# Second expert stage: combine weights spread in the four row quarters of the array, and every fourth low part computed by GpSimd

## The chip, the cores and the metric

The kernel runs on one core of a Trainium2 chip. The metric is the device time of one launch in microseconds (us), as the median of several launches. Inside the core, four engines work from queues of their own and wait for each other only on semaphores: TensorE (PE, the matrix products, with PEld as its loading of weights), VectorE (DVE), ScalarE (ACT) and GpSimd (POOL). SyncE (SP) issues DMAs.

## The reference

Two layers of cross attention, each followed by a mixture of experts, on 32 sequences of 128 tokens with 128 features. The change lies in the last of the four parts, the second mixture, which picks 8 of 64 experts of width 64 for each token. Cut to what matters:

```python
aff = xf @ centroids.T
_, idx = jax.lax.top_k(aff + expert_biases, 8)
w = jax.nn.sigmoid(jnp.take_along_axis(aff, idx, axis=1))
w = w / (jnp.sum(w, axis=-1, keepdims=True) + 1e-08)
cw = jnp.zeros((T, E)).at[jnp.arange(T)[:, None], idx].add(w)
h = jax.nn.silu(jnp.einsum('td,edf->etf', xf, W_up))
y = jnp.einsum('etf,efd->etd', h, W_down)
routed = jnp.einsum('etd,te->td', y, cw)
return silu(xf @ Ws_up) @ Ws_down + routed
```

The kernel computes all 64 experts for every token, and multiplies the hidden values by the combine weight `cw`, which is zero for an expert that was not picked.

## The kernel before

The program runs its stages one after the other: first attention, first experts, second attention (`attention1`, which also makes the router weights of the second mixture) and second experts (`experts1`). No engine of `experts1` starts before `attention1` has ended. There is no scheduler: every engine's order is written out by hand in the loops of `experts1`, and semaphores do the rest.

**Tiles of `experts1`.** The 4096 tokens are taken in `NG` = 8 groups of 512 tokens. The 64 experts of width 64 make `NFT` = 32 tiles of 128 hidden features, two experts in each. A 33rd step (`f` = 32) is the shared expert of 64 features. So there are 256 routed tiles. Values in float32 are split in a high and a low float16 part, and a product is made of three float16 products (high by high, low by high, high by low).

**One tile on each engine.**
- TensorE, `up`: line L1387 spreads the combine weights. The stationary operand is a piece of `sel`, a table of constants of 128 rows (64 rows for the high parts of the 64 experts' weights and 64 for the low parts), the moving operand is `CWT` (the weights, 128 rows by 512 tokens), and the result is the 128x512 tile of weights in a PSUM bank of `psW`. Lines L1396 to L1398 are the three products with `W_up`, into a bank of `psU`.
- ScalarE: `silu` (L1449) takes `psU` to `act_out`, `high` (L1455) rounds `hid` to float16 as `hid_hi`.
- VectorE: `multiply` (L1486) forms `hid` as `psW` times `act_out`, `low` (L1490) forms `hid_lo` as `hid` minus `hid_hi`.
- TensorE, `down`: L1406 to L1408, three products with `W_down` that accumulate in `psO`. It runs `LAG` = 3 tiles behind `up`.

So TensorE has seven products of 512 columns for each routed tile. At the end of a group `f` = 32 does the shared expert: its `up` has stationary operands of 128 rows by 64 columns, and its `down` (L1411) is a product in float32 with 64 rows. Then `copy_sum` (L1461), four transposes (`turn_sum`, L1418) and `add_x` (L1496) finish the group, at places inside the next group's steps. `high` runs one tile behind `silu` in ScalarE's order, and `low` one tile behind `multiply` in VectorE's. `hid`, `hid_hi` and `hid_lo` have four buffers each, `act_out` two, `psW` two banks, `psU` three.

GpSimd has no instruction in `experts1`. In `attention1` the VectorE steps `weights(7)` to `weights(9)` (L1203, L1205, L1207) split the 128x64 combine weights of a sequence in the high and the low part, side by side in `parts`, which TensorE then transposes (L1332) to a part of `CWT`.

Of the kernel before, what the change touches and what calls it, by code (L numbers as in the profile page):

```python
# [5 lines left out]
F16 = mybir.dt.float16  # L6
I32 = mybir.dt.int32
ALU = mybir.AluOpType
# [943 lines left out]


def attention1(nc, g):

# [3 lines left out]
    with ExitStack() as ctx:  # L959
# [80 lines left out]
        def _(dve):  # L1040
# [136 lines left out]
            def weights(part):  # L1177

                def work(h, p):
# [8 lines left out]
                    elif part == 1:  # L1188
                        st(V.reciprocal(sig[:, p, :], sig[:, p, :]))
                    elif part == 2:  # L1190
                        dve.wait_ge(top_steps, 4 * b + 4)
                        st(V.tensor_tensor(ws[:, p, :], sig[:, p, :], mask[:, p, :], ALU.mult))
                    elif part == 3:
                        st(V.tensor_reduce(wsum[:, p, :], ws[:, p, :], AX, ALU.add))
                    elif part == 4:
                        st(V.tensor_scalar(wsum[:, p, :], wsum[:, p, :], 1e-8, None, ALU.add))
                    elif part == 5:
                        st(V.reciprocal(wsum[:, p, :], wsum[:, p, :]))
                    elif part == 6:
                        st(V.tensor_scalar(cw[:, p, :], ws[:, p, :], wsum[:, p, :], None, ALU.mult))  # L1200
                    elif part == 7:
                        wait_free(dve, parts_turned, b, 2)
                        st(V.tensor_copy(parts[:, p, 0:E1], cw[:, p, :]))  # L1203
                    elif part == 8:
                        st(V.tensor_tensor(low[:, p, :], cw[:, p, :], parts[:, p, 0:E1], ALU.subtract))  # L1205
# [131 lines left out]
def experts1(nc, g):  # L1337
# [4 lines left out]
    with ExitStack() as ctx:  # L1342
# [3 lines left out]
        def sem(name):  # L1346
# [12 lines left out]
                                                                            sem("low_ready"), sem("down1_done"))  # L1359
        sum_ready, sum_turned, res_ready, stored = sem("sum_ready"), sem("sum_turned"), sem("res_ready"), sem("stored")  # L1360
        block = ctx.enter_context(nc.Block())
        psW, psU, psO, psR = [g.bank[0], g.bank[1]], [g.bank[2], g.bank[3], g.bank[6]], g.bank[4], g.bank[5]

# [14 lines left out]
        def _(pe):  # L1378
# [3 lines left out]
            def up(i, f):  # L1382
                x_hi, x_lo, weight = (x[:, ds(i * LOTS, LOTS), :].rearrange("p b t -> p (b t)") for x in (g.XT_hi, g.XT_lo, g.CWT))
# [12 lines left out]
                T.matmul(psU[f % 3][0:rows, :], hi, x_hi, start=True, stop=False)  # L1396
                T.matmul(psU[f % 3][0:rows, :], lo, x_hi, start=False, stop=False)  # L1397
                T.matmul(psU[f % 3][0:rows, :], hi, x_lo, start=False, stop=True).then_inc(up_done, 1)  # L1398
# [36 lines left out]
            turn_sum(NG - 1)  # L1435

        @block.scalar
        def _(act):
            def silu(i, f):
                act.wait_ge(up_done, i * NS + f + 1)  # L1440
                if f < NFT:
                    if not (first(i) and f < 2):
                        act.wait_ge(hid_ready, i * NFT + f - 1)
                    to, rows = act_out[:, f % 2, :], P
                else:
                    if not first(i):
                        act.wait_ge(down_done, i * NS)
                    to, rows = shared_out[:, :], F1
                nc.scalar.activation(to, psU[f % 3][0:rows, :], ACT.Silu, scale=1 / (X_SCALE * W_SCALE)).then_inc(silu_ready, 1)  # L1449

# [28 lines left out]
        def _(dve):  # L1479
            V = nc.vector  # L1480

            def multiply(i, f):
                dve.wait_ge(silu_ready, i * NS + f + 1)
                if not (first(i) and f < 4):
                    dve.wait_ge(low_ready, i * NFT + f - 3)
                V.tensor_tensor(hid[:, f % 4, :], psW[f % 2][:, :], act_out[:, f % 2, :], ALU.mult).then_inc(hid_ready, 1)  # L1486

# [28 lines left out]
def program(nc, d, out):  # L1516
# [6 lines left out]
    with ExitStack() as ctx:  # L1523
# [14 lines left out]
        with ExitStack() as late:  # L1538
# [23 lines left out]
            g.CWT = sb2("CWT", [P, NB, P], F16)  # L1562
            g.sel = sb2("sel", [P, NFT * P], F16)
            attention1(nc, g)
# [51 lines left out]
```

## Time and profile before

| what | us |
|---|---|
| median of 3 runs | 1359.12 |
| lowest and highest run | 1358.32, 1360.16 |
| profiled execution: span from the first to the last instruction | 1356.7 |
| `experts1` in the profile, from its first product (942.7) to its last addition (1353.9) | 411.2 |

The trace gives the profiled execution by its span alone. The span lies 2.4 us below the median, and the runs differ by 1.8 us among themselves.

How the views are read. A row of the timeline gives the start in us, the duration in us, the engine, the line, the operation, what it writes and reads, and in brackets how long the engine had been idle before it and what ended that. The duration of a product runs from its start to its last result, so it is longer than the distance to the start of the next one; how densely products follow each other is read from the starts. "128*64" behind a product is the size of its stationary operand, rows by columns. A row of the view by windows gives the stretch, its length, busy time and count of instructions for PE, PEld, DVE, ACT and POOL, then the granted clock of TensorE (1.00 is 2.4 GHz, 0.50 is 1.2 GHz), the DMA share and GB/s. A row of the view by lines gives the shape and count, then busy us in total and mean ns of one, and the idle time of the engine before such instructions with what ended it.

### The profile page before, as it was taken

The page shows a single profiled execution, that of the slowest core. Times are in us where ns is not written, and L with a number is a line of the kernel's source. Part 1 is how long each engine was busy: PE and PEld are TensorE (multiplying, and loading weights), DVE is VectorE, ACT ScalarE, POOL GpSimd, SP SyncE. Part 2 cuts the span into 40 slices and gives each one's busy share as a digit, 9 for nine tenths or more (in the row PEclk, how much of TensorE's full clock was granted, in tenths as well). Part 3 has the DMA queues.
Part 4 walks back from the last instruction along what each step waited for, and adds up shares of the span by engine and source line. Part 5 has one row for each costly group of instructions (what it writes and reads, how often), then busy time and mean ns, then how long its engine had stood idle before and what let it go on. Part 6 is the DMA issues. An engine that isn't in the chain of part 4 may idle for free. (4 is left out here: it accounts for less than half of the span.)

```text
span 1356.7 us, 31930 instructions
## 1 busy us (share of the span) xinstructions
PE 1179.6 (87%) x6576; PEld 718.0 (53%) x6577; DVE 1056.1 (78%) x3477; ACT 817.5 (60%) x1901; POOL 454.6 (34%) x661
## 2 busy tenths in 40 slices
PE   3899898999985299999995777777999999999998
PEld 1566666666664166666663655554444444444443
DVE  3789889988886466666664999998888888888886
ACT  2888888888884143434332433444777777777775
POOL 3567787777776200000003866662000000000000
PEclk9999555555555699999997555555999999999999
DMA  6111111111100111111112111110000000000000
GB/s 167 36 40 44 34 46 46 33 43 46 33 11 26 43 36 39 35 37 37 37 37 76 51 40 43 39 43 7 1 9 1 8 8 0 8 8 0 8 8 8
DMA packets 57789, 42.99 MB, mean 32 GB/s; under 512 B 7761, under 2 KB 54801, under 8 KB 57617
## 3 DMA queue, kind: packets, MB, share of 16 engines
q1 hardware_dynamic: 53248, 33.05, 8.8%
q0 software_dynamic: 4352, 8.92, 2.1%
q10 hardware_dynamic: 144, 0.52, 0.1%
q8 instruction: 17, 0.28, 0.1%
q14 instruction: 28, 0.22, 0.1%
HBM read 30.86 MB, written 11.60 MB: 31 GB/s over the span
## 5 line engine op out<-in xcount | busy, mean ns | idle before, releaser
L1486 DVE TENSOR_TENSOR hid<-psum,act_out 128x512 f32<-128x512 f32 x256 | 177.0, 691 | 68.9 <-ACT act_out L1449 68.9
L1449 ACT ACTIVATE act_out<-psum 128x512 f32<-128x512 f32 x256 | 152.9, 597 | 108.6 <-PE psum L1398 102.8
L1490 DVE TENSOR_TENSOR hid_lo<-hid,hid_hi 128x512 f16<-128x512 f32 x256 | 174.6, 682 | 5.1 <-ACT hid_hi L1455 5.1
L1016 POOL DMA_INDIRECT got<-ys,idx x64 | 67.2, 1049 | 302.7 <-DVE idx L1047 283.6
L1455 ACT ACTIVATE hid_hi<-hid 128x512 f16<-128x512 f32 x256 | 159.1, 621 | 0.0
L849 ACT ACTIVATE xtT<-psum 128x128 f32<-128x128 f32 x72 | 20.0, 278 | 175.2 <-PE psum L874 175.2
L942 DVE TENSOR_TENSOR hid<-y,z 128x512 f32<-128x512 f32 x72 | 49.8, 692 | 72.4 <-ACT y L855 72.4
L1387 PE MATMUL psum<-CWT,sel 128*128 (+1 forms) x256 | 97.6, 381 | 1.1 <-PEq L959 0.6
L1406 PE MATMUL psum<-hid_hi,W_hi 128*128 128x512 f16 x256 | 97.1, 379 | 0.5 <-DVE hid_lo L1490 0.5
L1396 PE MATMUL psum<-XT_hi,W_hi 128*128 (+1 forms) x256 | 97.5, 381 | 0.0
L1397 PE MATMUL psum<-XT_hi,W_lo 128*128 (+1 forms) x256 | 97.5, 381 | 0.0
L1398 PE MATMUL psum<-XT_lo,W_hi 128*128 (+1 forms) x256 | 97.3, 380 | 0.0
L1407 PE MATMUL psum<-hid_hi,W_lo 128*128 128x512 f16 x256 | 97.0, 379 | 0.0
L1408 PE MATMUL psum<-hid_lo,W_hi 128*128 128x512 f16 x256 | 97.0, 379 | 0.0
L389 DVE TENSOR_REDUCE mx<-psum 128x4 f32<-128x480 f32 x128 | 80.6, 650 | 20.7 <-PE psum L664 20.0
L586 ACT ACTIVATE e<-psum,e_scale 120x512 f32<-120x512 f32 x128 | 88.8, 694 | 11.2 <-PE psum L677 10.2
L899 PEld LDWEIGHTS psum<-w_down,hT 128*128 128x128 f32 x576 | 75.5, 191 | 35.5 <-issue 35.5
L677 PE MATMUL psum<-q2T,kT 32*120 32x128 f16 x512 | 84.3, 319 | 9.5 <-ACT q2T L576 9.1
L882 PE MATMUL psum<-w_up,xtT 128*128 x144 | 81.6, 649 | 12.2 <-DVE z L935 9.8
L586 ACT ACTIVATE e_hi<-psum,e_scale 120x512 f16<-120x512 f32 x128 | 89.2, 697 | 0.0
L292 POOL DMA_INDIRECT xs<-sent,slot x64 | 78.6, 1228 | 21.7 <-issue 19.8
L677 PEld LDWEIGHTS psum<-q2T,kT 32*120 32x120 f16 x512 | 60.2, 205 | 35.2 <-issue 22.7
(252 smaller groups left out, 3037.1 us busy)
## 6 DMA issues: line engine op xcount, KB each, us to landing
xt<-xs SPq DMA_DIRECT2D x72, 64.0 KB, 1.8
ys<-yt SPq DMA_DIRECT2D x72, 64.0 KB, 1.5
w_up<-in_w_up SPq DMA_DIRECT2D x32, 128.0 KB
b_row<-in_b_row SPq DMA_DIRECT2D x32, 128.0 KB, 3.4
stage<-in_w SPq DMA_DIRECT2D x32, 128.0 KB, 2.1
X<-in_x SPq DMA_DIRECT2D x4, 512.0 KB, 7.0
w_down<-in_w_down SPq DMA_DIRECT2D x32, 64.0 KB
out_x<-res SPq DMA_DIRECT2D x8, 256.0 KB, 2.3
```

Source lines behind the costliest of these rows:

```text
L586: last = A.activation(to, psT[j % 2][0:NK, :], ACT.Exp, bias=e_scale[0:NK, :], scale=float(HD) ** -0.5 / SPLIT ** 2)
L677: last = T.matmul(psT[j % 2][0:NK, P * k:P * k + P], kT[rows, p, P * k:P * k + NK], q2T[rows, p, P * k:P * k + P], start=True, stop=True)
L1387: T.matmul(psW[f % 2][:, :], g.sel[:, P * f:P * f + P], weight, start=True, stop=True)
L1396: T.matmul(psU[f % 3][0:rows, :], hi, x_hi, start=True, stop=False)
L1397: T.matmul(psU[f % 3][0:rows, :], lo, x_hi, start=False, stop=False)
L1398: T.matmul(psU[f % 3][0:rows, :], hi, x_lo, start=False, stop=True).then_inc(up_done, 1)
L1406: T.matmul(psO[:, :], g.W1_hi[:, at:at + P], hid_hi[:, f % 4, :], start=f == 0, stop=False)
L1407: T.matmul(psO[:, :], g.W1_lo[:, at:at + P], hid_hi[:, f % 4, :], start=False, stop=False)
L1449: nc.scalar.activation(to, psU[f % 3][0:rows, :], ACT.Silu, scale=1 / (X_SCALE * W_SCALE)).then_inc(silu_ready, 1)
L1455: nc.scalar.activation(hid_hi[:, f % 4, :], hid[:, f % 4, :], ACT.Copy).then_inc(high_ready, 1)
L1486: V.tensor_tensor(hid[:, f % 4, :], psW[f % 2][:, :], act_out[:, f % 2, :], ALU.mult).then_inc(hid_ready, 1)
L1490: V.tensor_tensor(hid_lo[:, f % 4, :], hid[:, f % 4, :], hid_hi[:, f % 4, :], ALU.subtract).then_inc(low_ready, 1)
```

## The change

- **Layout.** The columns of `parts`, and so the rows of `CWT`, stand in another order: four blocks of 32 rows. Block k holds the high and low parts of the experts that tiles k, k + 4, k + 8 and so on need. `sel` shrinks to 8 pieces of 128 columns. L1203, L1205 and L1207 now read and write with strides to make that order.
- **Spread.** One call of `spread` serves four tiles: four products, each with 32 rows of `sel` as stationary operand and 32 rows of the weights as moving operand, in the four row quarters of the array, each into a PSUM bank of its own (`psW` has four banks now). `spread(i, a)` stands on TensorE behind `up` and `down` of the step f = 4a, and waits for `hid_ready`, since tile 4a - 1 must have been multiplied before its banks are written again. VectorE's `multiply` of a tile 4a waits for `spread_done`.
- **Copy.** A new GpSimd program copies the group's 128x512 weights from `CWT` to `weight`, once for each group, after the spreads of the group before are done. The first spread of a group waits for that copy.
- **Low parts.** GpSimd, not VectorE, computes `hid_lo` of the tiles f = 3, 7, 11 and so on (8 in a group, 64 in all), in its own order between the copies. `down` of those tiles, and the `multiply` that reuses the buffer, wait for `pool_low_ready`.
- **Banks.** `psU` has two banks, not three; the shared expert's `up` goes to the bank of the transposes (`psR`).

```diff
@@ weights, in attention1
-                        st(V.tensor_copy(parts[:, p, 0:E1], cw[:, p, :]))
+                        st(V.tensor_copy(split_columns(parts[:, p, :], 0), by_group(cw[:, p, :])))
...
-                        V.tensor_scalar(parts[:, p, E1:2 * E1], low[:, p, :], 2048.0, None, ALU.mult).then_inc(parts_ready, 1)
+                        V.tensor_scalar(split_columns(parts[:, p, :], 1), by_group(low[:, p, :]), 2048.0, None, ALU.mult).then_inc(parts_ready, 1)
@@ experts1, TensorE
-                if f < NFT:
-                    if not (first(i) and f < 2):
-                        pe.wait_ge(hid_ready, i * NFT + f - 1)
-                    T.matmul(psW[f % 2][:, :], g.sel[:, P * f:P * f + P], weight, start=True, stop=True)
-                if not (first(i) and f < 3):
-                    wait_apart(g, pe, silu_ready, i * NS + f - 2)
+                if f == NFT:
+                    if not first(i):
+                        wait_apart(g, pe, res_ready, i)
+                elif not (first(i) and f < 2):
+                    wait_apart(g, pe, silu_ready, i * NS + f - (1 if f >= 2 else 2))
+                to = psU[f % 2] if f < NFT else psR
...
+            def spread(i, a):
+
+                if a == 0:
+                    pe.wait_ge(weights_ready, i + 1)
+                if not (first(i) and a == 0):
+                    pe.wait_ge(hid_ready, i * NFT + 4 * a)
+                for k in range(4):
+                    rows = slice(32 * k, 32 * k + 32)
+                    last = T.matmul(psW[k][:, :], g.sel[rows, P * a:P * a + P], weight[rows, :], start=True, stop=True)
+                last.then_inc(spread_done, 1)
...
-                    pe.wait_ge(low_ready, i * NFT + f + 1)
+                    if f % 4 == 3:
+                        pe.wait_ge(pool_low_ready, i * (NFT // 4) + f // 4 + 1)
+                    else:
+                        pe.wait_ge(low_ready, i * (NFT // 4 * 3) + f // 4 * 3 + f % 4 + 1)
...
+                    if f % 4 == 0 and f < NFT:
+                        spread(i, f // 4)
@@ experts1, GpSimd
+        @block.gpsimd
+        def _(pool):
+            def group(i):
+                if not first(i):
+                    pool.wait_ge(spread_done, i * (NFT // 4))
+                nc.gpsimd.tensor_copy(weight[:, :], g.CWT[:, ds(i * LOTS, LOTS), :].rearrange("p b t -> p (b t)")).then_inc(weights_ready, 1)
+                for f in range(3, NFT, 4):
+                    pool.wait_ge(high_ready, i * NFT + f + 1)
+                    nc.gpsimd.tensor_tensor(hid_lo[:, f % 4, :], hid[:, f % 4, :], hid_hi[:, f % 4, :], ALU.subtract).then_inc(pool_low_ready, 1)
+            group(0)
+            with pool.Fori(1, NG) as i:
+                group(i)
@@ experts1, VectorE
+                if f % 4 == 0:
+                    dve.wait_ge(spread_done, i * (NFT // 4) + f // 4 + 1)
...
-                    if f >= 1:
+                    if f >= 1 and f % 4:
                         low(i, f - 1)
```

How the order moves. TensorE in the middle of a group, one whole tile of the kernel before (the first row is the spread, the three next products are `up`, the last three `down`; a register row carries a wait's value):

```order
L1387 MATMUL psum<-CWT,sel 128x512 [waits hid1_ready]
L72 REGISTER_ALU
L1396 MATMUL psum<-XT_hi,W_hi 128x512 [waits silu_ready]
L1397 MATMUL psum<-XT_hi,W_lo 128x512
L1398 MATMUL psum<-XT_lo,W_hi 128x512
L1406 MATMUL psum<-hid_hi,W_hi 128x512 [waits low_ready]
L1407 MATMUL psum<-hid_hi,W_lo 128x512
L1408 MATMUL psum<-hid_lo,W_hi 128x512
```

The same engine after the change, at the step f = 8 of a group:

```order
L1408 MATMUL psum<-XT_hi,W_hi 128x512 [waits silu_ready]
L1409 MATMUL psum<-XT_hi,W_lo 128x512
L1410 MATMUL psum<-XT_lo,W_hi 128x512
L1430 REGISTER_ALU
L1432 MATMUL psum<-hid_hi,W_hi 128x512 [waits low_ready]
L1433 MATMUL psum<-hid_hi,W_lo 128x512
L1434 MATMUL psum<-hid_lo,W_hi 128x512
L1417 REGISTER_ALU
L1420 MATMUL psum<-weight,sel 128x512 [waits hid1_ready]
L1420 MATMUL psum<-weight,sel 128x512 x3
```

The spread has moved from the head of every tile to the end of every fourth, four products in a row, and the three steps between have six products each.

TensorE after the change at the head of a group (f = 0, then `down` of the group before at f = 30, then the first spread):

```order
L1410 MATMUL psum<-XT_lo,W_hi 128x512
L1430 ISA
L1432 MATMUL psum<-hid_hi,W_hi 128x512 [waits low_ready]
L1433 MATMUL psum<-hid_hi,W_lo 128x512
L1434 MATMUL psum<-hid_lo,W_hi 128x512
L1415 REGISTER_ALU
L1417 REGISTER_ALU [waits weights_ready]
L1420 MATMUL psum<-weight,sel 128x512 [waits hid1_ready]
```

The first spread of a group has gained a wait for GpSimd's copy, and everything behind it on TensorE stands behind that wait.

GpSimd after the change at the head of a group; the last row's operation follows seven times more, and then the next group's copy. Before, GpSimd has no row here:

```order
L1470 ISA [waits spread_done]
L1470 COPY weight<-CWT 128x512
L1472 ISA
L1473 TENSOR_TENSOR hid_lo<-hid,hid_hi 128x512 [waits high_ready]
L1472 REGISTER_ALU
```

So the copy for a group stands behind the low part of the last tile (f = 31) of the group before.

## Rows read from the trace of the kernel before

**Rows 1.** Page, part 4: lines on the chain that ended last.

```profile
PE psum L1396 4%; PE psum L1397 4%; PE psum L1398 4%; PE psum L1387 4%; PE psum L1406 4%; PE psum L1407 4%; PE psum L1408 4%; PE psum L1411 1%; PE psum L1418 0%; DVE hid_lo L1490 0%; DVE hid L1486 0%; DVE res L1496 0%; ACT hid_hi L1455 0%; ACT act_out L1449 0%; ACT sumT L1461 0%
```

**Rows 2.** View by windows, the whole of experts1.

```profile
942.70:1353.90 411.20, 408.71 (x1864) 182.03 (x1864) 334.75 (x522) 295.99 (x530) 0.00 (x0) 1.00 0.02 5
```

**Rows 3.** View by lines over experts1: VectorE and ScalarE.

```profile
L1486 DVE TENSOR_TENSOR hid<-psum,act_out 128x512 f32<-128x512 f32 x256 | 177.0, 691 | 68.9 <-ACT act_out L1449 68.9
L1490 DVE TENSOR_TENSOR hid_lo<-hid,hid_hi 128x512 f16<-128x512 f32 x256 | 174.6, 682 | 5.1 <-ACT hid_hi L1455 5.1
L1455 ACT ACTIVATE hid_hi<-hid 128x512 f16<-128x512 f32 x256 | 159.1, 621 | 0.0
L1449 ACT ACTIVATE act_out<-psum 128x512 f32<-128x512 f32 x256 | 152.9, 597 | 108.6 <-PE psum L1398 102.8 <-DVE hid L1486 5.8
```

**Rows 4.** Timeline of TensorE: the spreads of two neighbouring tiles.

```profile
1209.14 0.38 PE L1387 MATMUL psum<-CWT,sel 128*128 x1
...
1210.66 0.38 PE L1387 MATMUL psum<-CWT,sel 128*128 x1
```

**Rows 5.** Timeline of TensorE at a group's end: tile 31, then the shared expert.

```profile
1193.30 0.38 PE L1396 MATMUL psum<-XT_hi,W_hi 128*128 x1
...
1194.38 0.38 PE L1408 MATMUL psum<-hid_lo,W_hi 128*128 128x512 f16 x1
1194.68 0.40 PE L1396 MATMUL psum<-XT_hi,ws_hi 128*64 x1
1194.92 0.38 PE L1397 MATMUL psum<-XT_hi,ws_lo 128*64 x1
1195.14 0.38 PE L1398 MATMUL psum<-XT_lo,ws_hi 128*64 x1
1195.45 0.39 PE L1406 MATMUL psum<-hid_hi,W_hi 128*128 128x512 f16 x1
1195.68 0.38 PE L1407 MATMUL psum<-hid_hi,W_lo 128*128 128x512 f16 x1
```

**Rows 6.** Timeline of ScalarE there: `high` of tile 31.

```profile
1196.05 0.62 ACT L1455 ACTIVATE hid_hi<-hid 128x512 f16<-128x512 f32 x1
```

**Rows 7.** First attention: products of two row quarters (timeline), granted clock (windows).

```profile
212.57 0.21 PE L677 MATMUL psum<-q2T,kT 32*120 32x128 f16 x1
212.60 0.21 PE L664 MATMUL psum<-kT,qT 24*128 24x120 f16 x1
212.63 0.21 PE L677 MATMUL psum<-q2T,kT 32*120 32x128 f16 x1
...
212.00:213.00 1.00, 0.90 (x13) 0.54 (x12) 1.00 (x5) 0.68 (x2) 0.92 (x3) 1.00 0.00 0
```

**Rows 8.** GpSimd by lines, whole span: a subtraction, a fill.

```profile
L256 POOL TENSOR_TENSOR e_lo<-e,e_hi 120x512 f16<-120x512 f32 x64 | 73.9, 1155 | 13.5 <-ACT e_hi L586 13.5
...
L119 POOL MEMSET vaug<- 128x576 f16 x1 | 0.6, 582 | 0.0
```

**Rows 9.** Timeline in first attention: GpSimd's subtraction with ScalarE and VectorE beside it.

```profile
114.23 0.68 ACT L586 ACTIVATE e_hi<-psum,e_scale 120x512 f16<-120x512 f32 x1
...
114.99 1.16 POOL L256 TENSOR_TENSOR e_lo<-e,e_hi 120x512 f16<-120x512 f32 x1 [0.34 <-ACT e_hi L586]
115.12 0.27 DVE L426 TENSOR_TENSOR X<-psum,X 128x128 f32 x1
...
123.76 1.14 POOL L256 TENSOR_TENSOR e_lo<-e,e_hi 120x512 f16<-120x512 f32 x1
124.00 0.93 DVE L352 SCALAR_TENSOR_TENSOR nmr<-mv,rstd 128x3 f32<-128x3 f32 x1 [1.09 <-POOL rstd L242]
```

**Rows 10.** VectorE by lines from 600 to 950 us: splitting the combine weights.

```profile
L1205 DVE TENSOR_TENSOR low<-cw,parts 128x64 f32<-128x64 f32 x32 | 6.8, 213 | 0.0
...
L1207 DVE TENSOR_SCALAR parts<-low 128x64 f16<-128x64 f32 x32 | 6.1, 191 | 0.0
```

**Rows 11.** Timeline at the end of the program: the last tile's low part.

```profile
1349.14 0.69 DVE L1490 TENSOR_TENSOR hid_lo<-hid,hid_hi 128x512 f16<-128x512 f32 x1 [0.64 <-ACT hid_hi L1455]
```

More of the change, by code:

```diff
@@ L951, in _, with by_group, split_columns @@
             pipeline(dve, [(2, multiply), (1, add_bias), (3, down_bias)], NT, 6)
+def by_group(x):
+    return x.rearrange("p (a g w) -> p a g w", a=NFT // 4, g=4)
+def split_columns(x, part):
+    return x.rearrange("p (g a w l) -> p a g w l", g=4, a=NFT // 4, l=2)[:, :, :, :, part]
 def attention1(nc, g):
@@ L1360, in experts1 @@
         sum_ready, sum_turned, res_ready, stored = sem("sum_ready"), sem("sum_turned"), sem("res_ready"), sem("stored")
+        spread_done, pool_low_ready = sem("spread_done"), sem("pool_low_ready")
+        weight, weights_ready = sb("weight", [P, N], F16), sem("weights_ready")
         block = ctx.enter_context(nc.Block())
-        psW, psU, psO, psR = [g.bank[0], g.bank[1]], [g.bank[2], g.bank[3], g.bank[6]], g.bank[4], g.bank[5]
+        psW, psU, psO, psR = [g.bank[0], g.bank[1], g.bank[2], g.bank[3]], [g.bank[4], g.bank[5]], g.bank[6], g.bank[7]
         def first(i):
@@ L1382, in up @@
             def up(i, f):
-                x_hi, x_lo, weight = (x[:, ds(i * LOTS, LOTS), :].rearrange("p b t -> p (b t)") for x in (g.XT_hi, g.XT_lo, g.CWT))
-                if f < NFT:
-                    if not (first(i) and f < 2):
-                        pe.wait_ge(hid_ready, i * NFT + f - 1)
-                    T.matmul(psW[f % 2][:, :], g.sel[:, P * f:P * f + P], weight, start=True, stop=True)
-                if not (first(i) and f < 3):
-                    wait_apart(g, pe, silu_ready, i * NS + f - 2)
+                x_hi, x_lo = (x[:, ds(i * LOTS, LOTS), :].rearrange("p b t -> p (b t)") for x in (g.XT_hi, g.XT_lo))
+                if f == NFT:
[4 more added lines that the diff above has]
+                to = psU[f % 2] if f < NFT else psR
                 if f < NFT:
@@ L1395, in up @@
                     hi, lo, rows = ws_hi[:, :], ws_lo[:, :], F1
-                T.matmul(psU[f % 3][0:rows, :], hi, x_hi, start=True, stop=False)
-                T.matmul(psU[f % 3][0:rows, :], lo, x_hi, start=False, stop=False)
-                T.matmul(psU[f % 3][0:rows, :], hi, x_lo, start=False, stop=True).then_inc(up_done, 1)
+                T.matmul(to[0:rows, :], hi, x_hi, start=True, stop=False)
+                T.matmul(to[0:rows, :], lo, x_hi, start=False, stop=False)
+                T.matmul(to[0:rows, :], hi, x_lo, start=False, stop=True).then_inc(up_done, 1)
+            def spread(i, a):
[7 more added lines that the diff above has]
+                last.then_inc(spread_done, 1)
             def down(i, f):
@@ L1443, in silu @@
                         act.wait_ge(hid_ready, i * NFT + f - 1)
-                    to, rows = act_out[:, f % 2, :], P
+                    to, of, rows = act_out[:, f % 2, :], psU[f % 2], P
                 else:
@@ L1447, in silu @@
                         act.wait_ge(down_done, i * NS)
-                    to, rows = shared_out[:, :], F1
-                nc.scalar.activation(to, psU[f % 3][0:rows, :], ACT.Silu, scale=1 / (X_SCALE * W_SCALE)).then_inc(silu_ready, 1)
+                    to, of, rows = shared_out[:, :], psR, F1
+                nc.scalar.activation(to, of[0:rows, :], ACT.Silu, scale=1 / (X_SCALE * W_SCALE)).then_inc(silu_ready, 1)
             def high(i, f):
@@ L1483, in multiply @@
                 dve.wait_ge(silu_ready, i * NS + f + 1)
+                if f % 4 == 0:
+                    dve.wait_ge(spread_done, i * (NFT // 4) + f // 4 + 1)
                 if not (first(i) and f < 4):
-                    dve.wait_ge(low_ready, i * NFT + f - 3)
-                V.tensor_tensor(hid[:, f % 4, :], psW[f % 2][:, :], act_out[:, f % 2, :], ALU.mult).then_inc(hid_ready, 1)
+                    if f % 4 == 3:
+                        dve.wait_ge(pool_low_ready, i * (NFT // 4) + f // 4)
+                    else:
+                        dve.wait_ge(low_ready, i * (NFT // 4 * 3) + f // 4 * 3 + f % 4 - 2)
+                V.tensor_tensor(hid[:, f % 4, :], psW[f % 4][:, :], act_out[:, f % 2, :], ALU.mult).then_inc(hid_ready, 1)
             def low(i, f):
@@ L1562, in program @@
             g.CWT = sb2("CWT", [P, NB, P], F16)
-            g.sel = sb2("sel", [P, NFT * P], F16)
+            g.sel = sb2("sel", [P, NFT // 4 * P], F16)
             attention1(nc, g)
@@ L1584 @@
     c[:, C_J:C_J + NT] = np.arange(NT)
-    sel = np.zeros((P, NFT * P), np.float16)
-    spread = np.arange(E1)[:, None] == np.arange(NFT * P) // F1
-    sel[:E1], sel[E1:] = spread * H_SCALE, spread * H_SCALE / 2048
+    r, m = np.arange(P)[:, None] % 32, np.arange(NFT // 4 * P)[None, :]
+    sel = ((r // 4 == m // P) & (r // 2 % 2 == m % P // F1)) * np.where(r % 2, H_SCALE / 2048, H_SCALE)
+    sel = sel.astype(np.float16)
     d = {
```

2 lines of the change are left out of this document (1 added, 1 removed).

## The prediction

> **What bounds the kernel now.** I read the chain that ended last first. In the second experts it names TensorE's lines and next to nothing else: the seven products of a tile with about 4% of the span each [rows 1]. The windows say the same of the whole stage: of 411.2 us TensorE is busy 408.7, at a granted clock of 1.00, that is 2.4 GHz, and GpSimd does nothing [rows 2]. A busy TensorE need not be at its peak, so I read starts instead: from one tile's spread to the next tile's are 1.52 us, seven products, 0.217 us each [rows 4]. The engine issues them without a gap. The others have room: per tile VectorE needs 0.691 + 0.682 = 1.37 us, ScalarE 0.621 + 0.597 = 1.22 us, and ScalarE's idle time is ended by the last product of `up`, VectorE's by ScalarE [rows 3]. So an edit of this stage is worth what it does to TensorE's row of starts, as long as 1.37 us of VectorE per tile stays below what TensorE then needs.
>
> **The spread: four products in four quarters.** Removed are 256 products of 128 rows, four per four tiles, 4 x 0.217 = 0.869 us. Added are 64 calls of four products of 32 rows. The trace has no such call with 512 columns; its nearest rows are products of 24 and 32 rows in the first attention, at the same clock of 1.00. There products of two different row quarters start alternately, 0.03 us apart, though each runs 0.21 us [rows 7]: two in one quarter lie 0.06 us apart, and another quarter's fits between them for nothing. So quarters run at the same time, and a start costs 0.03 us. I take it that four do as two do: 0.217 + 3 x 0.03 = 0.31 us.
>
> To this comes the change of the array's shape, once in and once out. The stage shows such a change where the shared expert's 64 columns come: 0.30 and 0.24 us between starts going in, 0.31 and 0.23 coming back, instead of four times 0.217 [rows 5]; together 0.21 us. That is a change of columns, not of rows; I take it as the nearest row, at the same clock, on the same neighbours. A call then costs 0.31 + 0.21 = 0.52 us, and saves 0.35. Over 64 calls: **-22.5 us**. Ends: no cost for the change of shape, 0.31 us, -35.8; each change waits for the whole tail of a product, 0.38 - 0.217 = 0.16 us [rows 4], 0.63 us a call, -15.3.
>
> By the Trainium skill's page "TensorEngine Tiling (Array Packing)", section "Key Properties", a change of tiling mode drains TensorE. Read to the letter that is the tail of 0.16 us twice, which is the dear end above; the rows of this stage show 0.21 us for a pair of changes, not 0.32, so I keep 0.21. By the letter the sum below would end at about 1352.5.
>
> **The copy at the head of a group.** This is the change's price. GpSimd's order puts the copy for the next group behind its low part of tile 31, and TensorE's first spread of a group waits for the copy. I lay it on the times of before, leaving out L1387. `high` of tile 31 ends at 1196.05 + 0.62 = 1196.67 [rows 6]; nothing that the change removes stands between that tile's `up` and it [rows 5]. GpSimd starts 0.08 us after ScalarE ends (114.23 + 0.68 to 114.99) [rows 9], the low part takes 1.155, the time of the same operation on 120 rows [rows 8]: 1197.9. The copy is not in the trace. Its bounds: a fill, which reads nothing, at 512 of 576 columns of 0.582 us, 0.52; the subtraction, which reads two, 1.155 [rows 8]. It reads one input, and I take 0.65, nearer the fill. With 0.05 for the semaphore TensorE may spread at 1198.6. TensorE itself comes there with three products of `down` (two more behind 1195.68, so 1196.11 [rows 5]), then six (`up` of f = 0, `down` of f = 30), 1.30, and 0.1 for the shape: 1197.5. It stands 1.1 us, and everything on its queue stands with it. Seven such boundaries (the first group's copy has no low part before it, and three products to hide behind): **+7.7 us**; by the bounds of the copy 6.7 to 11.2.
>
> **The low parts.** VectorE loses a quarter of its subtractions, 64 x 0.68 us, which nobody waits for: at nothing. What it still does per four tiles, 4 x 0.691 + 3 x 0.682 = 4.8 us, lies below TensorE's 24 x 0.217 + 0.52 = 5.7. On GpSimd a low part takes 1.155 instead of 0.68. Cover: from the end of `up` of the next tile, `high` ends after a tail of 0.16, a step, 0.60 and 0.62, about 1.4 us [rows 3, 4]; with 0.08 + 1.155 + 0.05 the low part is there after 2.7. TensorE asks for it after four triples and a spread, 4 x 0.65 + 0.52 = 3.1 us. 0.4 us are left, so nothing. At the program's end there is no cover: instead of 0.69 us behind `high` [rows 11] it is 0.08 + 1.155, **+0.5 us**.
>
> **New waits and banks.** `spread` waits for the `multiply` of the tile before: `silu` and `multiply` after the tail are 0.16 + 0.60 + 0.69 and two steps, 1.5 us, while TensorE has three triples, 1.95 us, to do. `multiply` of a tile 4a gets its weights after one triple and the spread, 0.65 + 0.52 + 0.16 = 1.3 us, instead of 0.8; that delays one `multiply` in four by half a microsecond, just where VectorE has no `low` to do. `psU` with two banks asks for a `silu` two tiles back, done 0.8 us after a tile that lies 1.95 us back. All at nothing; the cover is TensorE's own work.
>
> **The second attention.** The three splitting operations, 64 columns each, get strides. L1207 took 0.191 us, the subtraction of as many columns 0.213 [rows 10]; if strides bring it there, 32 x 0.022 = **+0.7 us**, at most twice that. `sel` is a quarter as large and loaded long before its reader: nothing.
>
> **Sum.** -22.5 + 7.7 + 0.5 + 0.7 = -13.6 us, made against the profiled span: 1356.7 to 1343.1. That span lies 2.4 us below the median of 1359.1, and the same offset gives 1345.5. Bounds together: -35.8 with the cheap copy (and TensorE 0.1 us earlier at each boundary, 7.4) is -27 or 1332; the dear ends of both are -15.3 + 11.2 + 1.2 = -3, or 1356.
>
> **The rivals.** (a) *The quarters do not run side by side with 512 columns and four result banks.* For it: the trace shows two quarters, and only 128 columns. Against: nothing in those rows says that two is the end. If the four ran one after the other, a call would cost 4 x 0.217 + 0.21 = 1.08 us, 64 x 0.21 = +13.4, and with 8.9 for boundary, end and strides the time is 1381, slower. It decides from a call of 0.73 us: above that the saving of 64 calls is below 8.9 us. (b) *Only two run at a time*: 2 x 0.217 + 0.06 + 0.21 = 0.70 us, saves 10.6, loses 8.9: 1357.5, no change. (c) *GpSimd and VectorE block each other.* The trace shows an operation of VectorE on 3 columns that takes 0.93 us and ends 0.03 us after GpSimd's subtraction, while another with an input in PSUM takes 0.27 us for 128 columns beside one [rows 9]. `low` has both inputs in SBUF, as that slow one has. A GpSimd low part held up by a whole `low` of 0.68 us comes 0.28 us after TensorE wants it: 64 x 0.28 = 18 us, 1363. It decides from a delay of 0.4 us. Against: the `low` before it in VectorE's order starts a `silu` earlier, and the next one waits for the next tile's `high`, at least 1.3 us later. (d) *The change of shape costs nothing* with weights loaded ahead: 1332. The Trainium skill's page "TensorE: Matmul & The Clock Gate", section "Measured speedup vs the span model", gives 3.07 times for four row tiles with 512 columns; by that a call is an estimated 0.28 us and the time about 1331.
>
> **How the numbers follow.** The forecast, 1345.5 (its own range 1335 to 1356), gets 0.68; (a) 0.10, (b) 0.06, (c) 0.06, (d) 0.10. About 0.2%, 2.7 us, is what a measurement of this kernel can tell from no change. Faster by more: the forecast and (d), with 0.01 off for the dear ends and the lighter half of (c) on, 0.80. Slower by more: (a) and the heavier half of (c), 0.13. Within: (b) and that 0.01, 0.07. The range of eight in ten is 1331 to 1358: it takes in the forecast, (b) and most of (d).
>
> **What would show it.** Right: the four products of a spread start within about 0.1 us, the call takes about 0.5 us of TensorE's starts, TensorE waits about 1.1 us for `weight` at seven boundaries and nowhere else, and the stage is about 14 us shorter. Wrong: starts of the four 0.2 us apart (a), in pairs (b), idle time of TensorE ended by GpSimd's `hid_lo` (c), or a copy far from 0.65 us. A clock below 1.00 in the stage would break every term.

## The result, and the profile after

The changed kernel takes 1340.84 us (median of 4 runs, 1339.77 to 1341.34) against 1359.38 us before (median of 4): the ratio is 0.9862, with a 95% interval of 0.9849 to 0.9876. That is 18.5 us less; 13.6 were forecast. The profiled execution spans 1337.9 us (1356.7 before) and lies 2.9 us below the median of its runs.

Where the 18.8 us between the two profiled spans went: from the first product of `experts1` to its last addition it is 411.1 us before (942.75 to 1353.84, just inside the window of [rows 2]) and 394.1 after (940.99 to 1335.03), so 17.0 us came out of the stage that was changed, and 1.8 us ahead of it.

View by windows, all of `experts1` after the change (columns as in [rows 2]):

```profile
940.95:1335.05 394.10, 383.75 (x1864) 157.70 (x1864) 291.89 (x458) 296.58 (x530) 78.49 (x72) 0.99 0.02 5
```

TensorE issues as many products as before and is busy 25 us less. Now it also stands idle for 10.4 us of the stage (2.5 before), which answers [rows 2]. What it waits for is in the view of the waits, TensorE only, from 940 us on (total us, times, longest; the rows left out are single waits of 1.3 us or less):

```profile
PE psum L1420 <- POOL weight L1470: 7.1, 7, 1.0
...
PE psum L1432 <- POOL hid_lo L1473: 1.0, 1, 1.0
...
```

Seven times it waits 1.0 us for GpSimd's copy, once for GpSimd's low part, at the program's end. Between the seven group heads this view shows no further gap; the starts show two small ones, which come below. The chain on the page has changed from TensorE's seven lines [rows 1] to this:

```profile
issue 21%; POOL 5%; PE 3%; DVE 0%; POOLq 0%; ACT 0%; ACTq 0%
POOL hid_lo L1473 4%; PE psum L1408 0%; PE psum L1410 0%; PE psum L1409 0%; PE psum L1432 0%; PE psum L1433 0%; PE psum L1434 0%; POOL weight L1470 0%; PE psum L1420 0%; DVE hid L1532 0%; DVE hid_lo L1536 0%; POOLq L1472 0%; ACT act_out L1490 0%; PE psum L1437 0%; DVE res L1542 0%
```

This chain is not to be read as "GpSimd is the bound". It comes to the copy, goes back along GpSimd's own queue, and from there on counts time in which GpSimd stood with nothing to do ("issue 21%", and the engines' shares add up to 8% only). The waits and TensorE's starts tell what the chain here does not.

**One spread.** Timeline of TensorE after the change, a spread in the middle of a group; the four products of the call stand in one row (x4), and the rows of PEld are the loads of their weights:

```profile
1176.88 0.38 PE L1434 MATMUL psum<-hid_lo,W_hi 128*128 128x512 f16 x1
1177.19 0.10 PEld L1420 LDWEIGHTS psum<-weight,sel 32*128 32x128 f16 x4 [0.42 <-issue]
1177.19 0.39 PE L1420 MATMUL psum<-weight,sel 32*128 32x512 f16 x4
1177.52 0.10 PEld L1408 LDWEIGHTS psum<-XT_hi,W_hi 128*128 128x128 f16 x1 [0.23 <-issue]
1177.52 0.39 PE L1408 MATMUL psum<-XT_hi,W_hi 128*128 x1
1177.53 0.10 PEld L1409 LDWEIGHTS psum<-XT_hi,W_lo 128*128 128x128 f16 x1
1177.75 0.38 PE L1409 MATMUL psum<-XT_hi,W_lo 128*128 x1
```

All four products lie within 0.39 us, while one alone takes 0.384 (median of L1420's 256): they start within 0.01 us of each other. From L1434 to L1409 are 0.87 us. Without the call there would be two starts of 0.216, so the call costs 0.44 us (0.433 as the median of the trace's unrounded starts), in place of four spreads of 0.217 [rows 4]. The starts go 0.31 (into the other shape), 0.33 (out of it, one stream included), 0.23. Inside the stream a product's weights are loaded ahead (1177.53 for the product at 1177.75); those of the spread are loaded only as it starts, at 1177.19, and so are L1408's behind it, at 1177.52.

**The head of a group.** Timeline after the change, TensorE, ScalarE and GpSimd; [rows 5, 6] are the same place before:

```profile
1182.88 0.62 ACT L1496 ACTIVATE hid_hi<-hid 128x512 f16<-128x512 f32 x1
1183.57 1.16 POOL L1473 TENSOR_TENSOR hid_lo<-hid,hid_hi 128x512 f16<-128x512 f32 x1 [4.57 <-ACT hid_hi L1496]
1184.02 0.38 PE L1434 MATMUL psum<-hid_lo,W_hi 128*128 128x512 f16 x1
1184.66 0.61 POOL L1470 COPY weight<-CWT 128x512 f16 x1
1185.41 0.40 PE L1420 MATMUL psum<-weight,sel 32*128 32x512 f16 x4 [1.02 <-POOL weight L1470]
```

ScalarE's `high` of tile 31, GpSimd's low part of it, then the copy, then the spread: 1.39 us between TensorE's last `down` and the spread, where a change of shape alone takes 0.31. That is 1.08 us of standing still, seven times.

### The profile page after: what moved, and what is told of

It reads as the page before. It is cut to its first block and busy times, and to the rows that moved or that the text cites. A ratio compares the mean times of both kernels' runs of the same rounds, so it can differ in the third digit from the quotient of the medians.

```text
span 1337.9 us, 32065 instructions
## 1 busy us (share of the span) xinstructions
PE 1156.3 (86%) x6576; PEld 696.1 (52%) x6577; DVE 1014.4 (76%) x3413; ACT 818.2 (61%) x1901; POOL 532.8 (40%) x733
## 5 line engine op out<-in xcount | busy, mean ns | idle before, releaser
L1473 POOL TENSOR_TENSOR hid_lo<-hid,hid_hi 128x512 f16<-128x512 f32 x64 | 74.0, 1157 | 311.6 <-ACT hid_hi L1496 311.6
L1536 DVE TENSOR_TENSOR hid_lo<-hid,hid_hi 128x512 f16<-128x512 f32 x192 | 130.8, 681 | 0.0
L1408 PE MATMUL psum<-XT_hi,W_hi 128*128 (+1 forms) x256 | 98.5, 385 | 0.6 <-PEq L969 0.6
L1409 PE MATMUL psum<-XT_hi,W_lo 128*128 (+1 forms) x256 | 97.8, 382 | 0.0
L1434 PE MATMUL psum<-hid_lo,W_hi 128*128 128x512 f16 x256 | 97.0, 379 | 0.0
L256 POOL TENSOR_TENSOR e_lo<-e,e_hi 120x512 f16<-120x512 f32 x64 | 73.8, 1154 | 13.3 <-ACT e_hi L586 13.3
```

The lines of the kernel that those rows point to most:

```text
L1408: T.matmul(to[0:rows, :], hi, x_hi, start=True, stop=False)
L1409: T.matmul(to[0:rows, :], lo, x_hi, start=False, stop=False)
L1434: T.matmul(psO[:, :], g.W1_hi[:, at:at + P], hid_lo[:, f % 4, :], start=False, stop=False).then_inc(down_done, 1)
L1473: nc.gpsimd.tensor_tensor(hid_lo[:, f % 4, :], hid[:, f % 4, :], hid_hi[:, f % 4, :], ALU.subtract).then_inc(pool_low_ready, 1)
L1536: V.tensor_tensor(hid_lo[:, f % 4, :], hid[:, f % 4, :], hid_hi[:, f % 4, :], ALU.subtract).then_inc(low_ready, 1)
```

## The experiments

Experiments 3, 4, 5 and 8 were run once. Where a kernel has several runs they lie within 2.6 us of each other; the effects of these four are 13 us and more.

**1. All low parts on VectorE again**, and only the copy on GpSimd. This leaves the spread, and takes away what the copy stood behind.

```diff
-                for f in range(3, NFT, 4):
-                    pool.wait_ge(high_ready, i * NFT + f + 1)
-                    nc.gpsimd.tensor_tensor(hid_lo[:, f % 4, :], hid[:, f % 4, :], hid_hi[:, f % 4, :], ALU.subtract).then_inc(pool_low_ready, 1)
...
-                    if f >= 1 and f % 4:
+                    if f >= 1:
                         low(i, f - 1)
```

> All low parts by VectorE again, the four-quarter spread and GpSimd's copy stay. Theory: the 1.09 us that TensorE waits at each of seven group heads is GpSimd's low part of tile 31 standing before the copy; without it the copy is done before TensorE asks, so 7 x 1.09 us go, and about 0.5 to 1 at the end of the program: 1332 to 1333 us against 1340.8. Rival: VectorE needs GpSimd's help once TensorE takes 1.4 us a tile (VectorE 1.37), and the low parts come late: 1340 or more, with TensorE's idle time ended by VectorE's low part.

Measured: 1331.35 us (4 runs, 1330.6 to 1332.58), ratio to the kernel before 0.9798 (0.9782 to 0.9814), 9.5 us below the changed kernel. Timeline around a group's head, GpSimd's copy and TensorE's last `down` and first spread:

```profile
1173.55 0.61 POOL L1467 COPY weight<-CWT 128x512 f16 x1 [46.98 <-PE psum L1420]
1179.78 0.38 PE L1431 MATMUL psum<-hid_lo,W_hi 128*128 128x512 f16 x1
1180.09 0.40 PE L1420 MATMUL psum<-weight,sel 32*128 32x512 f16 x4
```

The copy is done 5.9 us before it is wanted, and the head's call starts after 0.31 us like any other. The view by lines shows that VectorE carries the whole load:

```profile
L1523 DVE TENSOR_TENSOR hid<-psum,act_out 128x512 f32<-128x512 f32 x256 | 177.0, 691 | 43.4 <-PE psum L1420 21.2 <-ACT act_out L1484 17.2 <-issue 0.4
L1527 DVE TENSOR_TENSOR hid_lo<-hid,hid_hi 128x512 f16<-128x512 f32 x256 | 174.6, 682 | 5.1 <-ACT hid_hi L1490 5.1
```

With 256 low parts it still idles 43 us of the stage. So the move of low parts to GpSimd bought nothing in the changed kernel and cost 9.5 us. Of these 7 x 1.08 = 7.6 us are the heads and 0.5 the end of the program; another 0.6 is the call at f = 8 (below), which costs at most 0.48 us here and 0.56 in the changed kernel. Together that is 8.7 us, and by 8.7 us (394.05 to 385.31) the profiled stage is shorter; the rest of the 9.5 lies between medians of four runs. This is the fastest kernel of the study.

**2. The copy in front of the low part of tile 31**, the low parts left on GpSimd: the same wait removed by order alone.

```diff
+            def copy(i):
+                nc.gpsimd.tensor_copy(weight[:, :], ...).then_inc(weights_ready, 1)
...
                 for f in range(3, NFT, 4):
+                    if f == NFT - 1 and not last:
+                        pool.wait_ge(spread_done, i * (NFT // 4) + NFT // 4)
+                        copy(i + 1)
                     pool.wait_ge(high_ready, i * NFT + f + 1)
```

> GpSimd keeps its low parts, but copies the next group's weights after the last spread of a group (f = 28) and before the low part of tile 31. Theory: only the order in GpSimd's queue costs the 1.09 us; TensorE's wait at the group heads goes, 1333 us, within 1 us of the kernel with all low parts on VectorE. Rival: the wait is that of the copy itself or of the loop's branch on GpSimd: the wait stays above 0.5 us a group, 1337 or more.

Measured: 1332.84 us (4 runs, 1332.4 to 1334.12), ratio to before 0.981 (0.9793 to 0.9826). In the view of TensorE's waits the copy is gone, and of GpSimd only the end of the program is left:

```profile
PE psum L1432 <- POOL hid_lo L1476: 1.0, 1, 1.0
```

Timeline of the same kernel: the copy starts more than 5 us ahead of the spread that reads it.

```profile
1175.43 0.61 POOL L1468 COPY weight<-CWT 128x512 f16 x1
...
1180.81 0.39 PE L1420 MATMUL psum<-weight,sel 32*128 32x512 f16 x4
```

The seven waits came from the place of the copy in GpSimd's order, and from nothing else about the copy. Taking them away gives 8.0 us.

**3. All four products of a spread in one quarter.** The weights of three of every four tiles are then those of other experts; the instructions and their sizes are the same.

```diff
-                    rows = slice(32 * k, 32 * k + 32)
+                    rows = slice(0, 32)
```

> All four products of a spread read rows 0 to 31, the same quarter of the array (so the weights of three tiles in four are wrong). Theory: what saves is that the four quarters run side by side; in one quarter the four starts lie 0.216 us apart, a call costs about 1.08 us instead of 0.43, and 64 x 0.65 = 41 us are lost: about 1382, slower than the kernel before. Rival: a product of 32 rows is shorter by itself, or it is the place at the end of every fourth step that saves: about 1341.

Measured: 1383.14 us, one run. Timeline of TensorE, one call:

```profile
1178.88 0.38 PE L1434 MATMUL psum<-hid_lo,W_hi 128*128 128x512 f16 x1
1179.19 1.03 PE L1420 MATMUL psum<-weight,sel 32*128 32x512 f16 x4
1180.16 0.39 PE L1408 MATMUL psum<-XT_hi,W_hi 128*128 x1
```

The four now take 1.03 us instead of 0.39. Each waits for the stream of the one before, (1.03 - 0.38) / 3 = 0.217. From L1434 to L1408 are 1.28 us, less one start of 0.216 is 1.06 us for the call, and 0.01 more at the next start. That is rival (a) made to happen, at 1381 by its working and 1383 measured. So the gain of the change is that the quarters run at once. Fewer rows in the array earn nothing by themselves.

**4. Only two quarters** (0, 1, 0, 1), with the weights of half the tiles those of other experts.

```diff
-                    rows = slice(32 * k, 32 * k + 32)
+                    rows = slice(32 * (k % 2), 32 * (k % 2) + 32)
```

> The four products of a spread use the quarters 0, 1, 0, 1 (the weights of half the tiles are wrong). Theory: products of one quarter follow 0.216 us apart, different quarters run side by side, so a call costs 0.217 + 0.216 + 0.21 = 0.65 us: 14 us more, 1355, which is what the prediction's rival of two at a time would have given. Rival: what counts is the number of starts in a quarter that is still busy, and the order 0, 1, 0, 1 blocks more: up to 0.86 us a call, 1368.

Measured: 1353.82 us, one run. Timeline of TensorE, one call:

```profile
1179.88 0.38 PE L1434 MATMUL psum<-hid_lo,W_hi 128*128 128x512 f16 x1
1180.19 0.60 PE L1420 MATMUL psum<-weight,sel 32*128 32x512 f16 x4
1180.73 0.39 PE L1408 MATMUL psum<-XT_hi,W_hi 128*128 x1
```

Read as in experiment 3: two streams in a row, 0.60 us in all, and 0.85 - 0.216 + 0.01 = 0.64 us for the call. Rival (b) put it at 0.70 and the time at 1357.5.

**5. Each spread issued twice**: eight products instead of four, the second set writing the same values into the same banks. This separates what a set costs by its stream from what a call costs by its change of shape.

```diff
-                for k in range(4):
+                for k in (0, 1, 2, 3, 0, 1, 2, 3):
```

> Every spread issues its four products twice, in the order of quarters 0 to 3 and again 0 to 3. Theory: of a call's 0.43 us the stream of 512 columns is 0.217 and the change of the array's shape 0.21, once in and once out; the second set adds only its stream, so a call costs 0.65 us: 64 x 0.22 = 14 us more, 1355. Rival: the 0.21 belongs to each set of products (their weights, their banks): 64 x 0.43 = 27 us more, 1368.

Measured: 1354.42 us, one run. Timeline of TensorE, one call of eight products:

```profile
1180.30 0.38 PE L1434 MATMUL psum<-hid_lo,W_hi 128*128 128x512 f16 x1
1180.62 0.61 PE L1420 MATMUL psum<-weight,sel 32*128 32x512 f16 x8
1181.16 0.39 PE L1408 MATMUL psum<-XT_hi,W_hi 128*128 x1
```

Eight products take 0.61 us where four take 0.39: the second set adds 0.22, one stream. Over 64 calls that is 14 us; measured are 13.6. So of a call of 0.433 us, 0.217 is the stream of four products side by side, and the other 0.21 is paid once per call.

**6. `sel` loaded at its old size of 1 MB**, three quarters of it unread.

```diff
-            g.sel = sb2("sel", [P, NFT // 4 * P], F16)
+            g.sel = sb2("sel", [P, NFT * P], F16)
```

> The table sel is loaded at its old size, 1 MB instead of 256 KB; only its first quarter is read. Theory: the large load stood beside the first gathers of the second attention, whose first landing came 1.6 us later before the change; so about 1.5 us come back: 1342.3 against 1340.8, and the first addition of a gathered tile about 1.5 us later in the trace. Rival: that difference between the two traces is chance from one execution to the next: no change, 1340.8.

Measured: 1342.32 us (4 runs, 1341.79 to 1342.68), 1.5 us above the changed kernel. In the changed kernel the view of the transfers has the load of `sel` so (size, us from issue to landing):

```profile
sel<-in_sel SPq DMA_DIRECT2D x1, 256.0 KB, 2.6
```

and its timeline the first gather of the second attention and the first addition that uses one:

```profile
729.55 0.99 POOL L1026 DMA_INDIRECT got<-ys,idx  x1 [271.43 <-DVE idx L1057]
733.37 0.74 DVE L1069 SCALAR_TENSOR_TENSOR X<-got,gate,X 128x128 f32<-128x128 f32 x2 [4.27 <-DMA got<-ys,idx]
```

With `sel` at 1 MB, transfers and then timeline:

```profile
sel<-in_sel SPq DMA_DIRECT2D x1, 1024.0 KB, 5.2
```

The same two places of the timeline with that load:

```profile
729.93 0.99 POOL L1026 DMA_INDIRECT got<-ys,idx  x1 [271.86 <-DVE idx L1057]
735.44 0.74 DVE L1069 SCALAR_TENSOR_TENSOR X<-got,gate,X 128x128 f32<-128x128 f32 x2 [5.96 <-DMA got<-ys,idx]
```

From the first gather to the first use are 3.82 us with the small load and 5.51 with the large one (5.38 in the kernel before). All profiles of this document agree: 3.8 to 4.0 us in the seven kernels with the small load, 5.3 to 5.5 in the three with the large one. The load of a table that nobody wants for another 200 us stood beside the one gather that everybody waits for.

**7. The kernel before, with every fourth low part on GpSimd** and nothing else changed. The added loop is the one of the change, without the copy.

```diff
+                for f in range(3, NFT, 4):
+                    pool.wait_ge(high_ready, i * NFT + f + 1)
+                    nc.gpsimd.tensor_tensor(hid_lo[:, f % 4, :], hid[:, f % 4, :], hid_hi[:, f % 4, :], ALU.subtract).then_inc(pool_low_ready, 1)
...
-                    if f >= 1:
+                    if f >= 1 and f % 4:
                         low(i, f - 1)
```

> The kernel before with one part of the change alone: every fourth low part by GpSimd. Theory: VectorE's low parts are covered by TensorE's own products, so this is worth nothing, and costs some 0.5 us at the program's end, where the last low part is waited for: 1359.1 to 1360. Rival: VectorE's 1.37 us of work per tile held TensorE up somewhere: below 1357.

Measured: 1359.97 us (11 runs, 1358.6 to 1361.16) against 1359.18 (15 runs), ratio 1.0006 (0.9996 to 1.0015). That part of the change is worth nothing on its own either: 44 us of VectorE's work less (64 x 0.682), and no time gained, because VectorE was not what TensorE waited for.

**8. GpSimd's low part computed twice**, the second time after the first has ended. This measures the cover that the prediction put at 0.4 us.

```diff
+                    nc.gpsimd.tensor_tensor(hid_lo[:, f % 4, :], hid[:, f % 4, :], hid_hi[:, f % 4, :], ALU.subtract).then_inc(once, 1)
+                    pool.wait_ge(once, i * (NFT // 4) + f // 4 + 1)
                     nc.gpsimd.tensor_tensor(hid_lo[:, f % 4, :], hid[:, f % 4, :], hid_hi[:, f % 4, :], ALU.subtract).then_inc(pool_low_ready, 1)
```

> After the change, with GpSimd's subtraction done twice for each of its tiles, one behind the other, and the second one telling that it is ready. Theory: by the prediction's step a low part on GpSimd is there 0.4 us before TensorE asks; another 1.2 us makes it 0.8 us late, at 64 tiles 51 us: 1385 to 1395, and TensorE's idle time ends with GpSimd's low part. Rival: the low parts of GpSimd are covered by far more than 0.4 us: below 1350.

Measured: 1398.45 us, one run, 57.6 us above the changed kernel and 3 us above the upper end expected. The waits of TensorE in that kernel:

```profile
PE psum L1432 <- POOL hid_lo L1475: 35.8, 57, 2.2
PE psum L1420 <- POOL weight L1470: 15.7, 7, 2.2
```

Its timeline: GpSimd's second subtraction (the first ends at 1181.92), what VectorE does beside it, and the `down` that waits:

```profile
1182.00 1.16 POOL L1475 TENSOR_TENSOR hid_lo<-hid,hid_hi 128x512 f16<-128x512 f32 x1
1182.02 0.69 DVE L1534 TENSOR_TENSOR hid<-psum,act_out 128x512 f32<-128x512 f32 x1 [0.56 <-ACT act_out L1492]
1182.63 1.08 DVE L1538 TENSOR_TENSOR hid_lo<-hid,hid_hi 128x512 f16<-128x512 f32 x1
1183.21 0.39 PE L1432 MATMUL psum<-hid_hi,W_hi 128*128 128x512 f16 x1 [0.66 <-POOL hid_lo L1475]
```

In the changed kernel a low part in the middle of a group ends 0.47 us (0.44 to 0.48) before the `down` that reads it starts:

```profile
1129.07 1.16 POOL L1473 TENSOR_TENSOR hid_lo<-hid,hid_hi 128x512 f16<-128x512 f32 x1 [4.46 <-ACT hid_hi L1496]
...
1130.70 0.38 PE L1432 MATMUL psum<-hid_hi,W_hi 128*128 128x512 f16 x1
```

1129.07 + 1.16 = 1130.23. With 0.05 us for the semaphore (1182.00 + 1.16 to 1183.21) the cover is 0.42 us, and it is so in 49 of the 64; the first of a group has 0.9 between the two, thanks to the transposes, and the last of a group and of the program none. The extra step is 1.16 and a gap of 0.08, so a regular low part should come 1.24 - 0.42 = 0.82 us late, and does: 0.66 of idle time and the tail of 0.16, which the profile counts as busy. 49 x 0.82 + 7 x 0.39 + 8 x 1.24 is 53 us of the 57.6.

The other 5 us are TensorE's clock. From the first spread behind a head to the second are 6.31 us, here as in the changed kernel, but 7.95 behind three of the seven heads: 3 x 1.64 = 4.9 us. View by windows of this kernel, behind one of the three; the other two have 0.51 as well:

```profile
998.50:1002.00 3.50, 3.50 (x12) 1.19 (x9) 1.60 (x3) 1.11 (x2) 0.00 (x0) 0.51 0.00 0
```

Just before each fall TensorE had stood 2.2 us for the copy. It stands as long at the other four heads, where the clock keeps 1.00, and the waits of 1.0 us in the changed kernel were followed by no fall. So a long wait can cost more than its length; why at three heads and not at all was not tried.

That run shows more. `low` on VectorE, 0.68 us in the changed kernel, takes 1.08 us where it overlaps GpSimd's subtraction, and ends 0.55 us after it; `multiply`, which has one input in PSUM, keeps its 0.69 beside the same instruction. By the Trainium skill's page "SBUF — State Buffer", section "SBUF: two separate sides", a VectorE instruction with two SBUF inputs and a GpSimd instruction that reads SBUF exclude each other, and the one that starts first holds the other off for its whole length. The trace agrees for the one order it has, GpSimd first (56 times), but for 0.13 us of `low`'s 0.68, which had run when GpSimd ended. In the changed kernel no `low` is longer than 0.683 us, and none overlaps a subtraction of GpSimd.

A spread that reads `CWT` directly, without GpSimd's copy, was not tried.

## Why the prediction was right, and where its terms were off

Forecast and result, in us of the profiled span; what stands on the right is worked out below from the rows above:

| term | predicted | measured |
|---|---|---|
| 64 spread calls | -22.5 | -27.9 |
| seven group heads | +7.7 | +7.6 |
| the last low part | +0.5 | +0.5 |
| new waits and banks | 0 | +2.1 |
| TensorE's clock at the stage's start | 0 | about +0.6 |
| `experts1` together | -14.3 | -17.1 (profiles: -17.0) |
| strides in the second attention | +0.7 | +0.2 |
| `sel` load | 0 | -1.6 |
| ahead of the first gather of the second attention | 0 | -0.4 |
| sum | -13.6 | -18.9 (spans: -18.8) |

The -0.4 ahead of the first gather can't be told from scatter: over the ten profiles here that gather starts anywhere from 729.5 to 731.4 us.

**What bounds the kernel: right.** Every term above was read off TensorE's starts and appears there. Experiment 7 is the other side of it: 44 us off VectorE gave nothing.

**The spread: mechanism right, one summand too dear.** The step that was off is "four do as two do: 0.217 + 3 x 0.03". The 0.03 came from products of the first attention [rows 7]. I had read their distance as the price of a start in another quarter; the four products here start within 0.01 us altogether, so a start costs about 0.003. The other summand, 0.21 for a pair of shape changes, was taken from a change of columns [rows 5] and carried over exactly: 0.31 + 0.33 + 0.23 - 3 x 0.217 = 0.22, and experiment 5 finds it independently as what remains of the call when the stream is known. That a change of rows would cost the same stood in no row of before; here the guess was lucky. 0.217 + 0.21 + 0.01 = 0.44 instead of 0.52, and 64 x 0.08 = 5 us is as much as the whole distance between forecast and result. That it is just as much is luck too: the other misses, +2.7 us (waits and clock) and -2.6 us (heads, strides, `sel` and gather), cancel. The Trainium skill's page "TensorE: Matmul & The Clock Gate", section "Measured speedup vs the span model", puts a tile's start at some 4 ns, and the trace agrees (three starts in 0.01 us). Its 3.07 times for such a pack is not what a stream of other products sees: four spreads of 0.217 against a call of 0.433 are 2.0 times, because of the shape changes. So rival (d) was right on the starts and wrong on the shape: its weights loaded ahead are not what the trace shows, where the spread's are loaded only as it starts (1177.19). Whether that late load is the price of the change or only goes with it, no run separates. By the letter of the Trainium skill's page "TensorEngine Tiling (Array Packing)", section "Key Properties", a change of tiling mode would drain the array. Here one costs 0.1 us, less than the tail of 0.16 by which the profile lets a product outlast its stream.

**The heads: right.** All three durations held: the subtraction 1.157 for 1.155, the copy 0.609 for 0.65 (rightly put near the fill of [rows 8]), TensorE standing 1.08 for 1.1. Experiments 1 and 2 remove the wait in two ways and get 9.5 and 8.0 us back. The prediction put the worth of the low parts on GpSimd at nothing, rightly, and did not go on to ask what they cost: they are what puts the copy behind 1.2 us of other work.

**The low parts: right.** Cover 0.42 us for 0.4 (experiment 8), nothing in the stage, 0.5 us at the end, where TensorE's last wait for a low part is 1.0 us and was 0.5. Rival (c) did not happen, for the reason given: VectorE's `low` runs earlier or later than GpSimd's. Its mechanism is real, as experiment 8 shows, at 0.4 us where the two do meet.

**"All at nothing" for the new waits: wrong by 2.1 us.** Two covers were lost. First, `down` of a group's tile 0 writes `psO`, and so waits for `copy_sum` of the group before. Timeline after the change, ScalarE's copy and TensorE's `up` and `down` at f = 3:

```profile
1188.94 0.60 ACT L1502 ACTIVATE sumT<-psum 128x512 f32<-128x512 f32 x1
1189.28 0.38 PE L1410 MATMUL psum<-XT_lo,W_hi 128*128 x1
1189.67 0.39 PE L1432 MATMUL psum<-hid_hi,W_hi 128*128 128x512 f16 x1
```

The copy ends at 1189.54, and `down` starts 0.39 us after the product before it, not 0.216. Before, a spread of 0.217 stood between the shared expert's product and that `down`, and covered this; it is gone from there. 0.17 us, at all seven heads. That a removed product may have been the cover of a wait was not asked. Second, at f = 8 VectorE has `add_x` in its row. VectorE there, and TensorE:

```profile
1196.56 0.68 DVE L1542 TENSOR_TENSOR res<-psum,X 128x512 f32<-128x512 f32 x1
1197.16 0.68 DVE L1532 TENSOR_TENSOR hid<-psum,act_out 128x512 f32<-128x512 f32 x1
...
1197.46 0.38 PE L1434 MATMUL psum<-hid_lo,W_hi 128*128 128x512 f16 x1
1197.90 0.40 PE L1420 MATMUL psum<-weight,sel 32*128 32x512 f16 x4
```

The `multiply` for which the spread waits ends at 1197.84, and the spread starts 0.44 us after the product before it, not 0.31: 0.13 us, seven times. Together 7 x 0.30 = 2.1. No run took these two away by themselves.

**TensorE's clock at the stage's start.** View by windows, one row before the change, then two after it:

```profile
945.00:946.00 1.00, 1.00 (x4) 0.15 (x1) 0.69 (x1) 0.25 (x1) 0.00 (x0) 0.63 0.00 0
...
944.00:945.00 1.00, 1.00 (x3) 0.30 (x2) 0.00 (x0) 0.59 (x2) 0.00 (x0) 0.50 0.03 8
945.00:946.00 1.00, 1.00 (x5) 0.31 (x3) 0.97 (x2) 1.00 (x3) 0.00 (x0) 0.90 0.00 0
```

At a granted clock of 0.50, 1.2 GHz, TensorE works for some 4.2 us from its first product at 940.99; before the change it was about 3.0 us, from 942.75. 1.2 us more at half the rate cost about 0.6. In the last 4.7 us ahead of the stage TensorE was busy for 0.6 to 0.7 us in both kernels. All profiles have the difference: the rise comes 2.8 and 3.0 us after the first product in the two kernels with the old spread, and 4.2 to 7.8 us after it in the eight with the new one. Why it comes later, and so differently from one profile to the next, was not tried.

**The second attention.** The strides made L1217 slower than taken, 0.234 us for L1207's 0.191 [rows 10], and the cast, which the prediction left as it was, 0.257 for 0.205, but from the first use of a gather to the stage's first product it is only 0.2 us longer (207.6 for 207.4): most of it lies beside other work. "`sel` is loaded long before its reader: nothing" was wrong. The sentence looked at who waits for the load, and not at what the load stands beside. Experiment 6 gives it back at 1.5 us.

## What to carry to other kernels

Small contractions put side by side in the array's quarters cost one stream for all and a fixed price for the change of shape (here 0.21 us a call at 2.4 GHz), so few large calls pay where many small ones don't. When work is moved to an idle engine, ask what already stands in that engine's order behind it: here 1.2 us of GpSimd work, which had no need to move, put the copy that TensorE needed on the path, and reordering one instruction gave back 8 us. Of every removed instruction ask also whether it was the cover of a wait, or, for a transfer, who shared the time with it.

## What the runs showed of the hardware that I had not expected

- Four products of 32 rows and 512 columns, in four quarters, start within 0.01 us; a second set adds 0.22 us, and the same four in one quarter start 0.217 us apart.
- Going to another shape and back costs 0.21 us whether columns or rows change (128x64 in [rows 5], 32x128 here).
- VectorE's subtraction with two SBUF inputs takes 1.08 us instead of 0.68 where it starts behind GpSimd's subtraction; GpSimd's own time stays at 1.16.
- In experiment 8 a wait of 2.2 us was followed at three of seven heads by 3.5 us at half the clock, which cost 1.64 us each (one profile).
- A load of 1 MB issued beside an indirect gather put off the first use of the gathered rows by 1.5 to 1.7 us, against the same load at 256 KB.
